# Last attention's end put in another order, and one product of the last layer given to GpSimd

### What does this kernel compute?

```python
# last attention, 16 heads of width 8, 16 batches of 64 tokens
logits = jnp.einsum('bhqd,bhkd->bhqk', q, k) * scale + bias
logits = jnp.where(mask == 0, -10000.0, logits)
probs = jax.nn.softmax(logits, axis=-1)
probs = jnp.where(jnp.isnan(probs), 0.0, probs)
out = jnp.einsum('bhqk,bhkd->bhqd', probs, v) ...
x = x + out @ W_o.T + b_o

# last feed-forward layer; act_qdq rounds to 16 bits by the maximum of the WHOLE tensor
x_ = act_qdq(layernorm(x))
up = act_qdq(x_ @ lpbq_dequant(w_up).T)
gate = act_qdq(x_ @ lpbq_dequant(w_gate).T)
sig = fixed_qdq_u16(jax.nn.sigmoid(gate))
gate = act_qdq(gate * sig)
o = act_qdq(gate * up)
x = x + o @ lpbq_dequant(w_down).T
```

### What was edited?

In the last attention, exponential and copies go tile by tile on ScalarE, where the exponential of one tile went ahead of the copies of the tile before. On VectorE the clearing of tile 6 goes ahead of the last maximum, and that of tile 7 and the divisions of tiles 5 and 6 go ahead of the first output sum. On TensorE projections 1 and 2 move ahead of tile 7's values, and four short runs of identity products are added.

In the last layer, the first rounding is shared with ScalarE, the maxima of up are spread between the gate's roundings, the product of gate and sigmoid for one chunk of three goes to GpSimd, the wait for up's full scale goes elsewhere, eight identity products stand in place of ten, and the last rounding is cut into 128, 256, 128 and 512 tokens in place of 256, 256 and 512.

```diff
@@ last attention, TensorE
                 turn(4, 1)
+                stay_busy(pe, 2, O_BANKS[4])
                 weigh_values(4)
+                pe.wait_ge(of_ready, 4)
+                stay_busy(pe, 4, O_BANKS[7])
                 turn(5, 0)
                 turn(5, 1)
+                stay_busy(pe, 2, O_BANKS[5])
                 weigh_values(5)
                 project(0)
                 turn(6, 0)
                 turn(6, 1)
+                stay_busy(pe, 2, O_BANKS[6])
                 weigh_values(6)
+                project(1)
                 turn(7, 0)
                 turn(7, 1)
+                project(2)
                 weigh_values(7)
-                project(1)
-                project(2)
                 project(3)
@@ last attention, VectorE
-                logits(7)
+                weigh_scores(7)
+                clear_nan(6)
+                maximum(7)
                 less_last_max()
-                clear_nan(6)
+                divide(5)
+                clear_nan(7)
+                divide(6)
                 add(0)
-                clear_nan(7)
-                divide(5)
                 add_stats(0)
-                divide(6)
                 add(1)
                 add_stats(1)
                 divide(7)
@@ last attention, ScalarE
-                exponential(3)
-                keep_turned(3, 0)
-                keep_turned(3, 1)
-                for t in range(LATE, NT + 1):
-                    if t < NT:
-                        exponential(t)
-                    if t - 1 >= LATE:
-                        keep_turned(t - 1, 0)
-                        keep_turned(t - 1, 1)
+                for t in range(LATE - 1, NT):
+                    exponential(t)
+                    keep_turned(t, 0)
+                    keep_turned(t, 1)
@@ ffn3, TensorE
                 pe.wait_ge(gt_ok, 2 * NCH)
-                stay_busy(pe, 10, 5)
+                stay_busy(pe, 8, 5)
                 maximum(OUT)
                 stay_busy(pe, 2, 5)
                 for k, (j0, j1) in enumerate(PIECES):
                     for j in range(j0, j1):
-                        if j % 2 == 0:
-                            pe.wait_ge(o_ok, min(j // 2 + 1, 3))
+                        if j in (0, 1, 3, 4):
+                            pe.wait_ge(o_ok, {0: 1, 1: 2, 3: 3, 4: 4}[j])
@@ ffn3, ScalarE
+                wait_h_fm(act)
+                act.wait_ge(scale_ok, X + 1)
+                AC.activation(h_fm[:, 512:1024], h_fm[:, 512:1024], ACT.Identity, bias=magic, scale=inv[:, X:X + 1])\
+                    .then_inc(gm_ok, 1)
...
-                AC.activation(tokens(up, 512, 512), tokens(up, 512, 512), ACT.Identity, bias=magic, scale=inv[:, OUT:OUT + 1]).then_inc(gt_ok, 1)
+                for start, n in ((128, 256), (512, 512)):
+                    v = tokens(up, start, n)
+                    AC.activation(v, v, ACT.Identity, bias=magic, scale=inv[:, OUT:OUT + 1]).then_inc(gt_ok, 1)
@@ ffn3, VectorE
-                marks = []
-                for k in range(2):
-                    v = h_fm[:, 512 * k:512 * k + 512]
-                    marks.append(dve_mark(V.tensor_scalar(v, v, inv[:, X:X + 1], MAGIC, ALU.mult, ALU.add)))
-                for k in range(2):
-                    v = h_fm[:, 512 * k:512 * k + 512]
-                    dve.wait_ge(dve_chain, marks[k])
-                    V.tensor_scalar(v, v, -MAGIC, None, ALU.add).then_inc(x_ok, 1)
+                v = h_fm[:, 0:512]
+                dve_link(V.tensor_scalar(v, v, inv[:, X:X + 1], MAGIC, ALU.mult, ALU.add))
+                V.tensor_scalar(v, v, -MAGIC, None, ALU.add).then_inc(x_ok, 1)
+                dve.wait_ge(gm_ok, 1)
+                v = h_fm[:, 512:1024]
+                V.tensor_scalar(v, v, -MAGIC, None, ALU.add).then_inc(x_ok, 1)
...
+                maxima(1, range(1))
                 gate_round(0)
+                maxima(1, range(1, 2))
                 gate_round(1)
-                maxima(1, range(2))
                 set_unit(dve, GS, ...)
+                maxima(1, range(2, 3))
                 gate_round(2)
-                maxima(1, range(2, 6))
-                weigh_gate(0)
-                weigh_gate(1)
-                ins = weigh_gate(2)
-                dve_link(ins)
+                maxima(1, range(3, 6))
+                bounded = bound_share(0)
+                shares_bounded.append(bound_share(1))
+                product = weigh_gate(0, bounded)
+                all_max(dve, UP)
+                dve.wait_ge(dve_chain, product)
+                gate_maximum(0)
+                bounded = bound_share(2)
+                product = weigh_gate(2, bounded)
+                dve.wait_ge(dve_chain, product)
+                gate_maximum(2)
+                dve.wait_ge(gate1_ok, 1)
+                dve_link(gate_maximum(1))
                 V.tensor_reduce(amax, gm[:, 0:NCH], AX.X, ALU.max).then_inc(col_ok, 1)
+                scale_of_up = dve_mark(full_scale(UP))
                 all_max(dve, GS)
+                dve.wait_ge(dve_chain, scale_of_up)
...
-                for q in range(2):
-                    v = tokens(up, 256 * q, 256)
-                    dve_link(V.tensor_scalar(v, v, inv[:, OUT:OUT + 1], MAGIC, ALU.mult, ALU.add))
-                    V.tensor_scalar(v, v, -MAGIC, None, ALU.add).then_inc(o_ok, 1)
+                first, last = tokens(up, 0, 128), tokens(up, 384, 128)
+                dve_link(V.tensor_scalar(first, first, inv[:, OUT:OUT + 1], MAGIC, ALU.mult, ALU.add))
+                V.tensor_scalar(first, first, -MAGIC, None, ALU.add).then_inc(o_ok, 1)
+                mark = dve_mark(V.tensor_scalar(last, last, inv[:, OUT:OUT + 1], MAGIC, ALU.mult, ALU.add))
+                v = tokens(up, 128, 256)
                 dve.wait_ge(gt_ok, 2 * NCH + 1)
+                V.tensor_scalar(v, v, -MAGIC, None, ALU.add).then_inc(o_ok, 1)
+                dve.wait_ge(dve_chain, mark)
+                V.tensor_scalar(last, last, -MAGIC, None, ALU.add).then_inc(o_ok, 1)
+                dve.wait_ge(gt_ok, 2 * NCH + 2)
@@ ffn3, GpSimd
+            @block.gpsimd
+            def _(pool):
+                pool.wait_ge(g_ok, 2)
+                pool.wait_ge(dve_chain, shares_bounded[0])
+                G.tensor_tensor(chunk(gate, 1), chunk(gate, 1), chunk(sig, 1), ALU.mult).then_inc(gate1_ok, 1)
```

More of the change, by code:

```diff
@@ L2463, in ffn3 @@
             s = lambda name: sem(f"ffn3_{name}")
-            col_ok, all_ps, scale_ok = s("max_cols"), s("max_all"), s("scale")
+            col_ok, all_ps, scale_ok, gate1_ok = s("max_cols"), s("max_all"), s("scale"), s("gate1_weighed")
             x_ok, mm_ps, gm_ok, g_ok, sig_ok, st_ok, up_ok, gt_ok, o_ok, y_ps = (
@@ L2528, in product @@
                     if m > 6:
-                        pe.wait_ge(gm_ok, m - 6)
+                        pe.wait_ge(gm_ok, m - 5)
                     PE.matmul(ps[:, banks[m], :], wT[:, c, :], h_fm[:, 512 * k:512 * k + 512],
@@ L2552, in _ @@
                     ins.then_inc(y_ps, 1)
+            shares_bounded = []
             @block.scalar
             def _(act):
+                wait_h_fm(act)
+                act.wait_ge(scale_ok, X + 1)
+                AC.activation(h_fm[:, 512:1024], h_fm[:, 512:1024], ACT.Identity, bias=magic, scale=inv[:, X:X + 1])\
+                    .then_inc(gm_ok, 1)
                 AC.activation(table[:, 1:2], table[:, 0:1], ACT.Sigmoid)
@@ L2625, in gate_round, with bound_share, weigh_gate, gate_maximum @@
                 def gate_round(c):
-                    dve.wait_ge(gm_ok, 2 * c + 2)
+                    dve.wait_ge(gm_ok, 2 * c + 3)
                     V.tensor_scalar(chunk(gate, c), chunk(gate, c), -MAGIC, None, ALU.add).then_inc(g_ok, 1)
-                def weigh_gate(c):
+                def bound_share(c):
                     dve.wait_ge(st_ok, c + 1)
[L2631 to L2636, removed]
+                    return dve_mark(V.tensor_scalar(chunk(sig, c), chunk(sig, c), -MAGIC, 65535.0, ALU.add, ALU.min))
+                def weigh_gate(c, bounded):
+                    dve.wait_ge(dve_chain, bounded)
+                    return dve_mark(V.tensor_tensor(chunk(gate, c), chunk(gate, c), chunk(sig, c), ALU.mult))
+                def gate_maximum(c):
                     return V.tensor_reduce(gm[:, c:c + 1], chunk(gate, c), AX.X, ALU.max, apply_absolute_value=True)
```

### What does the profiler show before the change?

The page is one execution under the profiler, slowest core; times in us unless marked ns, Lnnn a source line. Parts: engine busy times, 40 slices in busy tenths (PEclk is TensorE's granted clock), DMA queues, the critical chain, the costliest instruction groups (busy, mean ns, idle before and its releaser), DMA issues.

```text
span 476.7 us, 8639 instructions
## 1 busy us (share of the span) xinstructions
PE 398.6 (84%) x3401; PEld 263.3 (55%) x3401; DVE 364.0 (76%) x803; ACT 247.0 (52%) x424; POOL 109.0 (23%) x95
## 2 busy tenths in 40 slices
PE   3998989999999979784788888899999995868046
PEld 1665656566666657652354556475567763643045
DVE  3899646558445587888779986999899689687985
ACT  3765753333322333551788785865867324434931
POOL 3100000007970010008991544021330134000000
PEclk9999999999999999897999999999999998789659
DMA  7980000000000000062000002000000000000001
GB/s 237 355 288 3 2 1 1 1 0 1 0 1 1 0 3 2 1 244 109 2 1 0 3 1 67 0 2 0 2 1 1 2 0 3 1 0 0 1 0 45
DMA packets 11084, 16.51 MB, mean 35 GB/s; under 512 B 5274, under 2 KB 9764, under 8 KB 10148
## 3 DMA queue, kind: packets, MB, share of 16 engines
q1 hardware_dynamic: 10756, 15.17, 9.1%
q10 hardware_dynamic: 288, 0.79, 0.5%
HBM read 15.43 MB, written 0.52 MB: 33 GB/s over the span
## 4 chain that ended last, share of the span: by engine, by line
PE 50%; DVE 29%; ACT 11%; issue 7%; DMA 1%; POOL 1%; POOLq 0%; DVEq 0%; ACTq 0%
PE ps L808 7%; PE ps L813 7%; PE ps L847 7%; PE ps L2007 4%; PE ps L241 3%; PE ps L1659 2%; DVE arena L613 2%; PE ps L1997 2%; DVE arena L616 2%; PE ps L1645 2%; PE ps L2034 1%; DVE arena L635 1%; DVE stats L251 1%; DMA ctx_fm<-in_ctx_fm 1%; DVE arena L1800 1%
## 5 line engine op out<-in xcount | busy, mean ns | idle before, releaser
L926 DVE SCALAR_TENSOR_TENSOR arena<-ps,cols,arena 128x512 f32<-128x512 f32 x40 | 29.7, 750 | 42.4 <-PE ps L813 38.0
L822 ACT ACTIVATE arena<-ps,cols 128x512 f32<-128x512 f32 x40 | 27.4, 687 | 63.9 <-PE ps L808 63.8
L241 PE MATMUL ps<-const 128*128 128x256 f32 x170 | 43.0, 402 | 7.4 <-ACT arena L2590 4.4
L1800 DVE TENSOR_SCALAR arena<-ps 128x512 f32<-128x512 f32 x56 | 36.6, 684 | 9.2 <-PE ps L1645 5.2
L847 PEld LDWEIGHTS ps<-weights,arena 128*128 128x128 f32 x320 | 38.6, 192 | 8.1 <-issue 8.0
L241 PEld LDWEIGHTS ps<-const 128*128 128x128 f32 x170 | 32.4, 198 | 16.4 <-ACT arena L2590 4.7
L847 PE MATMUL ps<-weights,arena 128*128 128x128 f32 x320 | 39.2, 276 | 0.2 <-DVE x_tm L915 0.2
L813 PE MATMUL ps<-h_fm,weights 128*128 128x512 f32 x80 | 37.7, 593 | 0.7 <-DVE arena L926 0.7
L808 PE MATMUL ps<-h_fm,weights 128*128 128x512 f32 x80 | 37.7, 594 | 0.6 <-ACT h_fm L382 0.6
L1997 PE MATMUL ps<-h_fm,weights 128*128 128x512 f32 x64 | 30.3, 606 | 2.7 <-ACT arena L2375 1.9
L1645 PE MATMUL ps<-l2buf,picks_b 128*128 128x256 bf16 x160 | 26.6, 285 | 5.2 <-DVE arena L1800 3.7
(11 more groups left out here) (391 smaller groups left out, 877.1 us busy)
## 6 DMA issues: line engine op xcount, KB each, us to landing
weights<-in_moe_w SPq DMA_DIRECT2D x2, 2048.0 KB, 10.1
weights<-in_moe_w SPq DMA_DIRECT2D x3, 1280.0 KB
l2buf<-in_picks SPq DMA_DIRECT2D x1, 1664.0 KB, 8.2
rows<-in_rows SPq DMA_DIRECT2D x1, 1024.0 KB, 13.5
x_tm<-in_x SPq DMA_DIRECT2D x2, 256.0 KB, 5.2
ctx_fm<-in_ctx_fm ACTq DMA_DIRECT2D x1, 512.0 KB, 5.9
ctx_tm<-in_ctx SPq DMA_DIRECT2D x1, 512.0 KB, 14.3
mats<-in_mats SPq DMA_DIRECT2D x1, 512.0 KB, 14.7
```

The costliest lines, as they stand in the source:

```text
L241: PE.matmul(ps[:, bank, 0:256], ident, const[:, 0:256], start=True, stop=True)
L822: AC.activation(silu[:, k, :], ps[:, k, :], ACT.Silu, bias=bias_col(0, e, k)).then_inc(silu_ok, 1)
L926: V.scalar_tensor_tensor(out=glu[:, u % 2, k, :], in0=ps[:, 2 + k, :], scalar=bias_col(1, e, k), in1=silu[:, k, :], op0=ALU.add, op1=ALU.m ...
L1800: V.tensor_scalar(hat_rows(u, c), ps[:, m % 3, :], 0.0, 1.0, ALU.max, ALU.min).then_inc(near_ok, 1)
```

### What were the times without the change?

| what | us |
|---|---|
| median of three runs (478.5 to 480.2) | 478.88 |
| the profiled execution, its own time | 478.52 |
| the profiled execution, span of its records | 476.7 |
| span: TensorE matmul busy, VectorE busy | 398.6, 364.0 |
| span: ScalarE busy, GpSimd busy | 247.0, 109.0 |
| 400 to 410 us: VectorE busy, granted TensorE clock | 8.79, 0.56 |
| 410 to 420 us: VectorE busy, granted TensorE clock | 6.82, 0.93 |
| 440 to 450 us: VectorE busy, granted TensorE clock | 9.54, 0.78 |
| 450 to 460 us: VectorE busy, granted TensorE clock | 8.16, 0.50 |

### What was predicted before the run?

VectorE was taken to bound the last attention's late tiles, then a cross-engine chain; in the last layer, VectorE and five whole-tensor maxima. Gains summed to 5.85 us, so 473.0 us; predicted 473.2 us, range 470.4 to 476.2.

### Did it help?

The edit saved 1.0% of the run time.

The changed kernel took 474.87 us (473.35 to 476.38, five runs) against 478.88 us before (478.5 to 480.2, five runs). The ratio on record is 0.9897, with a 95% interval of 0.9871 to 0.9923; the two medians alone give 0.9916. A second series of it, on a chip where the kernel before took 480.14 us, gave 473.21 us and a ratio of 0.9854 (0.9829 to 0.9880). It is faster by about 0.8 to 1.5%.

What follows compares the result with a forecast made beforehand.

Steps and rivals of the forecast that it cites:

- end of the last attention: Last attention's end: clearings and divisions ahead and two projections off the tail return 3.0 of 3.5 us of VectorE waits.
- shared first rounding: Last layer: one of two magic additions leaves the path of the first product, 0.88 / 2 = 0.4 us.
- one maximum into idle time: Last layer: one of four maxima moves into earlier idle time, 2.48 / 4 = 0.6 us.
- one product to GpSimd: Last layer: a 1.22 us product leaves VectorE, less 0.3 us for VectorE slowed beside GpSimd: 0.9 us.
- two identity products fewer: Last layer: two of ten fewer let the last maximum go 0.6 us earlier, as they ended after VectorE's columns.
- smaller first piece of the last rounding: Last layer: last products start 0.7 us earlier, second piece holds them about 0.35 us, 5.67 us of products stay: 0.35 us.
- VectorE bounds the late tiles, the tail is a chain: Last attention: VectorE bounds late tiles until about 408 us, steady part unchanged; then a chain through TensorE, ScalarE and VectorE.
- The way to no gain: Last products: shorter waits leave TensorE at half clock, 5.67 us doubles and eats the whole sum, for 479 us.

### Why was the prediction right, and which terms were off?

The forecast was 473.2 us, from 470.4 to 476.2; 474.87 us was measured. The forecast added up six gains to 5.85 us. The changed kernel was run in two series, each with one trace. From the common point on, an instruction of VectorE just ahead of the stretch that changed, these traces are 5.26 and 5.55 us shorter than the one of before; the medians fell by 4.0 and 6.9 us. Term by term, measured between the same instructions of VectorE, in us:

| part of the kernel | forecast gain | first trace | second trace |
|---|---|---|---|
| end of the last attention | 3.0 | 3.74 | 3.42 |
| layer norm | none | -0.31 | -0.09 |
| shared first rounding | 0.4 | -0.50 | 0.26 |
| one maximum into idle time | 0.6 | 0.67 | 0.67 |
| one product to GpSimd | 0.9 | 1.40 | 1.40 |
| output's maximum | none | -0.01 | 0.00 |
| two identity products fewer | 0.6 | 0.00 | -0.38 |
| smaller first piece of the last rounding | 0.35 | 0.27 | 0.27 |
| sum | 5.85 | 5.26 | 5.55 |

The mechanism was right for most of the sum. That the sum came so close is partly luck: attention and GpSimd's stage gave 1.2 us more than forecast in the first trace, and the first rounding and the identity products 1.5 us less.

**The main cause.** The kernel is faster because the last attention's end was put in another order and TensorE's clock was held there: from the common point on, the last output sum starts 3.74 us sooner (31.41 us against 35.15), out of 5.26 us in all. With the new order alone the stage was 2.63 us shorter, with the identity products alone 1.46 us, and with both and the old last layer 3.43 us; that last kernel took 476.93 us against 480.18 us before. The rest is in the last layer, where one product moved to GpSimd gives 0.95 us. The layer norm between took 6.78 us in place of 6.47, which takes 0.3 us off. It took 6.56 to 6.81 us in all six traces of kernels with the attention's identity products and 6.47 us in both without them; that these products cause it was not shown.

**"VectorE bounds the late tiles, the tail is a chain": right.** The forecast let the steady part stay as long as it is; from the common point to the weighing of tile 7's scores it took 19.70 us before and 19.69 us after. Behind it VectorE had stood idle for 1.19 us ahead of the first output sum, with the division of tile 5 and later the clearing of tile 7 ready behind that sum, for 0.23 us on its own statistics, and for 2.32 us ahead of the second sum. These three waits add up to 3.74 us, and the whole gain of the first trace is 3.74 us. The forecast had 3.0 of the 3.5 us that it counted. What it left out is the clock. From 402 to 410 us TensorE had run at 0.50, so the copies' and the values' turn came late, and the first projection itself took 2.08 us, against 1.16 us at full clock in the changed kernel. Ten short identity products kept the clock at 1.00. They alone took the first wait away and left the second at 2.31 us. The order alone, with the clock at 0.70 from 400 to 410 us, took both away but left a new one of 1.01 us ahead of the clearing of tile 7, and gave 2.63 us.

**"The shared first rounding brings 0.4 us": mis-sized, and not a fixed number.** VectorE gave its first half over sooner, but TensorE was not free or not fast: in one trace the three identity products ahead of the layer's products ran at half clock for 2.77 us, so that the first product began 0.6 us after its half was ready, and the stage up to the gate's maximum took 7.95 us, 0.5 us more than before; in another trace of the same kernel, with the clock back at 1.00 by 424 us, it took 7.19 us, 0.26 us less, and in that of the kernel with only the gate's product put back 7.18 us. Taking those three identity products out made it 9.42 us, since the real products then ran at half clock until 428 us. The step that failed was to take TensorE as ready and at full speed whenever VectorE is.

**"One maximum into idle time, 0.6 us": right.** The stage from the gate's maximum to up's took 9.23 us against 9.90, in both traces; the four maxima behind the last rounding of the gate had become three, 2.48 us of instructions against 1.88.

**"One product to GpSimd, 0.9 us": the mechanism right, the size right.** The product is 1.22 us long, and the forecast took off 0.3 us for VectorE slowed beside GpSimd. With only this product put back on VectorE, its stage took 0.95 us longer: 1.21 us of product, less 0.26 us by which a clipping beside GpSimd's work was longer. The stage as a whole, from up's maximum to the gated product's, took 8.98 us in place of 10.38 and so gained 1.40 us. The other 0.45 us was not in the forecast. In the trace with the product put back, the scale of up, taken off the path, accounts for about 0.2 us of it (one small VectorE instruction of 0.16 us and its gap), and two clippings that now follow one another without a wait for another 0.2 us (the three clippings hold VectorE for 1.92 us in place of 2.14). GpSimd took 3.20 us for this product, not 2.28 as for the attention's subtraction of the same shape, and it still wasn't waited for. The Trainium skill says in "GPSIMD Engine Reference", section 8, that GpSimd shares its interfaces to SBUF with VectorE and that they contend when VectorE runs in a 2-port mode or with two SBUF inputs. The trace agrees in part: 3.20 against 2.28 us on GpSimd, and 0.94 us for the clipping against 0.68 us at the same place without GpSimd's work. But a product of VectorE with both inputs in SBUF, begun 0.2 us ahead of GpSimd's, took 1.22 us beside it, as it took without it.

**"Two identity products fewer let the last maximum go 0.6 us earlier": wrong for this kernel.** The stage from the output's maximum to the last rounding took 2.04 us as before in one trace and 2.42 us in the other. This is the step that failed most clearly. Eight identity products lasted 6.08 and 6.46 us where ten had lasted 6.08 us: TensorE's clock was at 0.50 until 462 us, 4.3 us after they had begun at 457.7 us, where in the kernel before it was at 0.50 until 462 us too, 2.4 us after the start at 459.6 us. The step took the duration of one identity product as given; how long it is hangs on how much of the run falls to the half clock, and that differed from trace to trace. With the three identity products ahead of the layer's products left out, the same eight took 5.24 us and the stage 1.51 us, 0.5 us less than before: about what was forecast, because the clock was back 3.6 us after their start, against 5.7 us in the second trace of the changed kernel. In the run with the attention's new order alone ten of them lasted 7.41 us, and 1.33 us of its gain were given back here.

**"A smaller first piece of the last rounding, 0.35 us": right in kind.** From the last rounding to the end it brought 0.27 us (7.45 us against 7.72): the last products began 0.53 us sooner behind the start of the rounding (1.00 us against 1.53), where 0.7 was forecast, but lasted 5.93 us in place of 5.67, where 0.35 us for the wait for the second piece was forecast.

**The way to no gain did not come about.** It was that TensorE would stay at the half clock through the last products and so double their 5.67 us. These 48 matmuls ran at full clock in both traces of the changed kernel. The clock did cost time, but earlier: 5.3 to 5.6 us were gained from the common point on, and the median fell by 4.0 us in the first series and by 6.9 us in the second. In the first series' profiled execution 3.09 us were lost in code that the change doesn't touch, behind two stretches with a clock of 0.63 and 0.66 that the other trace of the same kernel ran at 1.00. That such drops, in either kernel, explain the distance of 4.0 and of 6.9 us from the local gain in the other executions too is likely, but was not shown.

### What carries over to other kernels?

Where an engine that works through a fixed list waits for another in front of work that is already ready, move the ready work ahead of the wait; here this gave more than any instruction that was made shorter. Before taking away a few matmuls that only keep TensorE busy, look at the granted clock of the stretch: their length is not fixed (eight took from 5.24 to 6.46 us here), and the real products behind them can pay when they are gone. With effects of 1 us in 475, compare stages between the same instructions of several traces, since whole times move by more than that with the clock in parts that nobody changed.

### What did the runs show of the hardware?

TensorE's clock stood at one of two levels, 1.00 or 0.50 of its full speed; a figure between is the mean of a stretch in which it changed (in the kernel before 0.50 up to 462.5 us and 1.00 from 462.75 us, 0.82 as the mean from 462 to 464 us). The same kernel met the lower level at different places. Code that ran at 1.00 from 50 to 54 and from 96 to 100 us in one trace ran at 0.63 and 0.66 on average in another, and the first stage of the last layer took 7.95 or 7.19 us with no edit between them. The Trainium skill says in "TensorE: Matmul & The Clock Gate", section "What's actually happening", that the number of slow matmuls when a kernel starts differs from run to run of the same kernel; these traces show the same in the middle of a kernel. Not expected was how far this reaches: the same eight identity products at the same place took 6.08 and 6.46 us, and ten of them 6.08 us in the kernel before and 7.41 us in the one with the new order alone, where a gain made some 50 us earlier was partly lost again.
